# Where a decoder's attention places its half-array products: three groups per pair of heads, or two

**Profiler page.** How to read it: one execution, slowest core, us unless ns; L and a number is a source line. 1 busy time by engine, 2 the same in 40 slices (tenths; PEclk the granted TensorE clock), 3 DMA queues, 4 the chain that set the end, 5 groups by cost and what they waited for, 6 DMA issues and landing times.

```text
span 197.6 us, 3259 instructions; the slowest of 8 cores (192.8 to 197.6 us)
## 1 busy us (share of the span) xinstructions
PE 182.9 (93%) x1171; PEld 122.6 (62%) x1171; DVE 125.6 (64%) x226; ACT 117.9 (60%) x223; POOL 102.2 (52%) x88
## 2 busy tenths in 40 slices
PE   7948979999989899999999999998989999989994
PEld 7836748874555545754657454546886656458973
DVE  2568559686689793985955824115866887216744
ACT  2559586778897767567735546565444747734030
POOL 8112848448955878697695866493301792001000
PEclk9999699799999999999999999999999999999999
DMA  4994243825233677275576000000000000000000
GB/s 90 235 246 102 63 96 64 178 95 127 39 107 107 140 191 212 59 198 132 151 153 187 20 2 1 3 0 2 3 0 0 3 0 0 3 0 3 0 0 13
DMA packets 10955, 14.95 MB, mean 76 GB/s; under 512 B 4187, under 2 KB 5467, under 8 KB 10908
## 3 DMA queue, kind: packets, MB, share of 16 engines
q1 hardware_dynamic: 10940, 14.75, 30.6%
HBM read 8.36 MB, written 0.07 MB: 43 GB/s over the span
## 4 chain that ended last, share of the span: by engine, by line
PE 62%; DVE 14%; DMA 9%; ACT 7%; issue 5%; SPq 2%; ACTq 0%; DVEq 0%
PE bank L612 12%; PE bank L572 7%; PE bank L604 7%; PE bank L605 5%; DMA psums<-in_aux_q 4%; PE bank L627 3%; PE bank L869 3%; DMA qaux<-qhi 2%; DMA qaux<-w2s 2%; PE bank L635 2%; PE bank L748 2%; PE bank L547 2%; DVE mmax L1074 2%; DVE mneg L976 2%; ACT rope_s L1239 2%
## 5 line engine op out<-in xcount | busy, mean ns | idle before, releaser
L976 DVE TENSOR_REDUCE mneg<-bank 128x1 fp32r<-128x512 f32 x64 | 43.4, 686 | 22.9 <-PE bank L572 21.9
L1276 ACT ACTIVATE probs<-bank 128x512 f32<-128x512 f32 x64 | 38.0, 599 | 23.0 <-PE bank L605 22.1
L1432 POOL TENSOR_TENSOR psums<-psums,probs 128x512 f32<-128x512 f32 x32 | 45.2, 1413 | 8.8 <-ACT probs L1276 7.1
L572 PE MATMUL bank<-khaux,qaux 96*128 96x512 f32 x64 | 28.0, 446 | 3.4 <-DMA qaux<-qhi 1.5
L612 PE MATMUL bank<-probs,vst 128*64 128x512 f32 x128 | 30.8, 604 | 0.0
L604 PE MATMUL bank<-qaux,khaux 97*128 97x512 f32 x64 | 29.2, 456 | 0.8 <-ACT probs L1276 0.5
L1432 POOL TENSOR_TENSOR psums<-probs 128x512 f32<-128x512 f32 x16 | 20.4, 1277 | 11.6 <-ACT probs L1276 11.6
L605 PE MATMUL bank<-qfull,klohi 128*128 128x512 f32 x64 | 26.0, 406 | 0.0
L572 PEld LDWEIGHTS bank<-khaux,qaux 96*128 96x128 f32 x64 | 19.6, 311 | 8.6 <-DVE mneg L976 2.2
L659 PE MATMUL bank<-onesb 128*128 128x128 bf16 x314 | 23.7, 237 | 1.1 <-DVE onesb L886 1.1
L604 PEld LDWEIGHTS bank<-qaux,khaux 97*128 97x128 f32 x64 | 12.4, 194 | 18.8 <-issue 13.3
(11 more groups left out here) (203 smaller groups left out, 292.6 us busy)
## 6 DMA issues: line engine op xcount, KB each, us to landing
qfull<-qhi SPq DMA_DIRECT2D x16, 128.0 KB, 2.4
qfull<-qlo SPq DMA_DIRECT2D x16, 128.0 KB, 2.4
warena<-in_w SPq DMA_DIRECT2D x4, 512.0 KB, 3.7
w2s<-in_w SPq DMA_DIRECT2D x4, 512.0 KB, 4.4
qaux<-qhi SPq DMA_DIRECT2D x15, 128.0 KB, 2.3
cossin<-in_cos_sin SPq DMA_DIRECT2D x1, 512.0 KB, 7.8
warena<-in_rest_w SPq DMA_DIRECT2D x1, 512.0 KB, 9.3
prepw<-in_prep_w SPq DMA_DIRECT2D x1, 512.0 KB, 10.9
```

The lines of the kernel that those rows point to most:

```text
L572: nc.tensor.matmul(MAXB[t % 2][:], qaux[0:MROW, u].rearrange("k (q t) -> k t q", t=QT)[:, t], khaux[0:MROW, g], start=True, stop=True).the ...
L976: nc.vector.tensor_reduce(mneg[:, n % 2, t:t + 1], MAXB[t % 2][:], AX.X, ALU.max, negate=True).then_inc(a_mx, 1)
L1276: nc.scalar.activation(probs[:, n % 4, t], STB[t % 2][:], ACT.Exp, scale=HD ** -0.5).then_inc(a_exp, 1)
L1432: ins = nc.gpsimd.tensor_tensor(sums, probs[:, n % 4, 0] if t == 1 else sums, probs[:, n % 4, t], ALU.add)
```

**Starting point.**

- median of 3 runs: 198.88 us (198.34 to 215.75)
- profiled execution: 199.37 us, span 197.6 us (slowest core; cores 192.8 to 197.6)
- TensorE busy: 182.9 us (93%)
- VectorE busy: 125.6 us (64%)
- ScalarE busy: 117.9 us (60%)
- GpSimd busy: 102.2 us (52%)
- chain that ended last: PE 62%, DVE 14%, DMA 9%, ACT 7%
- TensorE busy in 65-75, 75-85, ..., 115-125 us: 9.05, then 10.00 in each of the five

**Computes.**

```python
x = x + attn(layernorm(x))      # 16 heads of 64, 4 key/value heads, rotary, ALiBi bias
x = x + xattn(layernorm(x), ctx)
x = x + ffn(layernorm(x))       # inner attention of 16 heads of 8, then 8 experts
# the part of this case, in attn, per head h:
s = q[h] @ k[h // 4].T / 8 + slope[h] * rel     # 512 x 512
p = softmax(s)
o[h] = p @ v[h // 4]
out = concat(o) @ Wo
```

**Change tried.** In the plan, for pairs 0 to 5, the first two of the four output steps move from position 0 of the odd slot to its position 1 (behind a projection, where that position has one). The second two move from position 2 of the odd slot to position 0 of the next, even slot, directly ahead of the denominators. The copy of the outputs moves from position 3 of the odd slot to position 1 of the even one. The last two pairs keep their order; pair 6 already has its last two output steps and its denominators together.

```diff
     for p in range(PAIRS - 2):
         v = 2 * p + 2
-        put(v + 1, 0, ("pv", p, 0), ("pv", p, 1))
-        put(v + 1, 2, ("pv", p, 2), ("pv", p, 3))
-        put(v + 1, 3, ("pvout", p))
-        put(v + 2, 0, ("den", p))
+        put(v + 1, 1, ("pv", p, 0), ("pv", p, 1))
+        put(v + 2, 0, ("pv", p, 2), ("pv", p, 3), ("den", p))
+        put(v + 2, 1, ("pvout", p))
         put(v + 2, 2, ("denout", p))
         put(v + 2, 3, ("rc", p))
         put(v + 3, 0, ("norm", p))
```

**Effect.** Slower: a run takes 3.1% more time than it did.

The changed kernel takes 205.19 us in the median of 6 runs (203.89 to 207.55), the kernel before 198.9 us in the runs beside them. The ratio is 1.031, with a 95% interval from 1.024 to 1.037: slower by 3%, some 6.1 us.

The account below looks back on a forecast made before the run. TensorE was taken to set the pace from about 72 to 131 us. From 198.9 us, minus 1.4 for boundaries, plus 2.3 for waits, gave 199.8, less a tenth for pairs 0 and 1: 199.7 us, range 198.0 to 200.9.

Parts of the forecast that it names:

- The small loss that was forecast: Whole kernel: saved boundaries of 1.4 us against waits of 2.3 us, taking 198.9 us to 199.7 us.
- A boundary between full-array and half-array products: One fewer per pair on TensorE, 0.34 us each; counted for pairs 2 to 5, a gain of 1.4 us.
- The first score product of each later odd slot waits for the exponential: TensorE waits 0.6 us plus 0.1 us restart ahead of slots 7, 9, 11; 0.2 us at 13; loss 2.3 us.
- For pairs 0 and 1 I count nothing: Boundaries saved in pairs 0 and 1 count nothing: TensorE would only wait longer for the transfer at 67.86 us.
- The moved copy of the outputs ... costs nothing: The copy, moved to position 1 of the even slot, falls into an idle 1.00 us of ScalarE: 0 us.

**Why the prediction was wrong.**

The prediction was 199.7 us, within 198.0 to 200.9; it came out at 205.2. The small loss that was forecast pointed the right way, but the loss was 6.1 us and not 0.8.

**The main cause.** ScalarE is behind at the end of slot 2, with two rotary copies (1.17 us) and two exponentials still to do, and the first score product of slot 3 needs a bank that the first of those exponentials empties. The kernel before did its first two output steps in just that time. With them one position later TensorE stands for 1.7 to 2.0 us, and then does them for the most part at half the clock. Moving these two steps of pair 0 alone, in the kernel before, made slot 3 3.6 us longer on most cores and the kernel 1.8% slower. Putting the first steps of all pairs back in the changed kernel took it from a ratio of 1.031 to 1.011.

**Step by step.**

- A boundary between full-array and half-array products costs 0.34 us: right. Two kernels both have the first steps at position 1; the one with three half-array groups per pair took 13.44, 12.73 and 12.23 us for the pairs of slots 8-9, 10-11 and 12-13, the changed kernel with its two groups 13.12, 12.40 and 11.89.
- The first score product of each later odd slot waits for the exponential by 0.6 us, and 0.1 us goes to the restart: nearly right. TensorE waited 0.49, 0.61 and 0.60 us ahead of slots 7, 9 and 11, and started 0.25 us late at slot 13. With the first steps moved alone, and so no boundary saved, the three pairs of slots from 8 to 13 took 0.8, 0.8 and 0.3 us more than in the kernel before, against the forecast 0.7, 0.7 and 0.2. In the changed kernel slots 8 to 13 together became 1.0 us slower (37.4 against 36.4), saved boundaries included.
- "For pairs 0 and 1 I count nothing", because TensorE waits 0.54 us for a transfer at 67.86 us: this is the step that failed. It took a later wait for a floor that swallows whatever happens ahead of it. A wait can give back only its own length and what hangs on it: slots 6 and 7, where the wait for the transfer is gone, did become 0.9 us faster (13.2 against 14.1). Ahead of it slot 3 lost 3.3 us (11.8 against 8.5) and slots 4 and 5 lost 1.8 (15.1 against 13.3; with the first steps moved alone they lost 1.5). The backlog was worked out for the slots where TensorE bounds and never for slots 2 to 5, though ScalarE is at its busiest there (4.5 to 4.7 of the 5 us from 50 to 55 us in the kernel before, on every core).
- The granted clock was not in the sum at all. Its fall is 1.6 us of slot 3's 3.3. With the first steps moved and nothing else changed, slot 3 took 12.1 us on cores where the clock fell and 10.5 us on the one core where it stayed at 1.00; in the changed kernel, with the wait filled by products of constants, it took 10.2 us instead of 11.8.
- "The moved copy of the outputs ... costs nothing": in the changed kernel no cost was seen from slot 6 on, where ScalarE has idle time of 1.00 us for it. At slot 4 it has none; there the copy stands between two rotary copies and the exponential that TensorE waits for, and the wait went from 0.50 to 0.99 us. No run moved the copy alone.

Laid out: +3.3 (slot 3), +1.8 (slots 4 and 5), -0.9 (6 and 7), +1.0 (8 to 13) makes 5.2 us of the measured 6.1. The rest is not behind these slots: from the first score product of slot 14 to the end every core takes 80.4 to 80.6 us in both kernels. Ahead of them the plan is the same in both, but the row-maximum product ahead of slot 3 starts at 40.1 to 44.8 us before and at 41.8 to 46.6 us after, by the core, with falls of the clock before 40 us that differ from core to core in both kernels.

The two halves of the change do not add up. With the first steps at position 1, merging the second ones with the denominators makes the slots from 3 to 13 1.2 us shorter (77.6 against 78.8). With the first steps in their old place the same merging makes them 1.4 us longer (73.7 against 72.3): 0.7 in slot 3, 1.8 in slots 4 and 5 and 0.4 in slots 8 and 9, less what the others gained. That is the part of the loss that putting the first steps back did not remove. How it is shared between the late copy and the missing block at position 2 was not tried.

The fall of the clock agrees with the Trainium skill, "TensorE: Matmul & The Clock Gate", section "HAM oscillation — how this bites in real kernels": where matmuls stand still for a transfer, the clock is throttled again and the next burst starts at the low rate, in its example behind waits of some 3 to 5 us. By that rule, the trace agrees, though the wait here is for ScalarE and only 1.73 to 2.00 us long: the products behind the wait of slot 3 took up to 3.63 us instead of 1.94, so that the wait was paid twice.

**What to carry to other kernels.**

Products that look movable can be what hides another engine's backlog: before moving them, take the other engine's timeline at that very place, and do it at each place that the loop makes, the crowded first rounds above all. A later wait gives back no more than its own length, so it is no reason to count the stretch ahead of it as nothing. A wait of TensorE of some 2 us is to be priced with the granted clock behind it. If it can't be removed, products of constants in it can be worth more than they cost, but look at the waits behind it too: filling the first wait alone moved the fall two slots on, and only with all three filled was the kernel clearly faster (a ratio of 1.012 and not 1.031).

**What the runs showed of the hardware.**

- A wait of 1.73 to 2.00 us was enough: on all eight cores of the changed kernel the granted clock of a stretch of 5 us behind it was 0.66 to 0.70, and the eight output products took 2.96 to 3.63 us instead of 1.94. It is not certain, though: with the same wait one core of eight kept 1.00 in each of two other kernels (10.5 us for slot 3, not 12.1).
- Removing one fall can bring on the next. With the first wait filled, the clock fell two slots later on all eight cores, at waits of 0.99 and 1.42 us that had left it alone on all eight when it had fallen before; with all three filled it held. Falls at that place were seen in other kernels too, on one core of eight each: twice where slot 3 had no long wait, and once behind a fall at slot 3.
- Merging two groups of half-array products saved 0.32 to 0.34 us in each of five measured comparisons of a pair of slots: slots 8-9, 10-11 and 12-13 with the first steps moved, and slots 10-11 and 12-13 with the first steps in their old place.
